# Three output groups instead of four, a pooled part added by VectorE, three tail taps moved from TensorE to VectorE

### What does this kernel compute?

```python
qkv = dwconv(einsum('bchw,oc->bohw', xn, w_qkv), w_dw, None, 1)
q, k, v = split(qkv, 3, axis=1)                       # 8 heads of 24 channels
attn = relu(einsum('bhcn,bhdn->bhcd', qn, kn) * temperature)
LP = relu(concatenate([resize(pool_s(part), (32, 32), 'linear') for s, part in zip((1, 3, 5, 7), quarters(v))]))
HP = concatenate([dwconv3(v[:72]), dwconv5(v[72:144]), dwconv7(v[144:])])
crpe = qn * HP + LP
out = Ch ** -0.5 * einsum('bhcd,bhdn->bhcn', attn, v) + crpe
y = x + einsum('bchw,oc->bohw', out, w_proj)
```

### Which lines change?

VectorE takes the pooled part from PSUM, applies the relu and adds it to the positional part in one operation, for the 128 channels and for the tail; ScalarE's three relus and their buffers go, and so does the output group of the pooled part. The pool sums of both halves are accumulated in one region of PSUM, so that VectorE only multiplies by the mask. Three tail taps move from TensorE to VectorE (22 to 25; GpSimd's 13 are then other taps, TensorE's go from 14 to 11). The inner taps among the Gram blocks stand at blocks 0, 1 and 2 instead of 0, 2 and 4. VectorE makes the attention weights after its operations on the positional part instead of before; TensorE weighs the projection before it spreads the pooled tail. The order of the output groups and some PSUM banks change.

```diff
-V_TAPS, N_G = 22, 13
+V_TAPS, N_G = 25, 13
-GRAM_INNER = (0, 2, 4)
+GRAM_INNER = (0, 1, 2)
...
-        ps.add((1, 5), [("vt", j) for j in range(4)] + [("qkt", b) for b in range(8)] + [("lp", 0, 0), ("lp", 0, 1), ("lp", 1)])
+        ps.add((1, 5), [("vt", j) for j in range(4)] + [("qkt", b) for b in range(8)] + [("lp", 0, 0), ("lp", 0, 1)])
+        ps.add((4,), [("lp", 1)])
...
-        ps.add((4, 5, 1), [("y", 0), ("y", 1), ("y", "tail")])
+        ps.add((6, 7, 5), [("y", 0), ("y", 1), ("y", "tail")])
...
-        SQUARES_AT, POOL_AT, WEIGHTS_AFTER = 14, 10, 3
+        SQUARES_AT, POOL_AT = 16, 13
...
# TensorE: pooling
-                        for hf in HALVES:
-                            blk = j - 1 + 4 * hf
-                            last = mm(acc[0:NPOOL, C * hf:C * hf + C], pool_m[:, blk, :], vtok[:, (j - 1) % 2, C * hf:C * hf + C], start=(j == 1 and hf == 0), stop=(j == 4))
+                        for hf, at, cols in ((0, 0, slice(0, C)), (1, C0, slice(C, C + C1)), (1, 0, slice(C + C1, 2 * C))):
+                            width = cols.stop - cols.start
+                            last = mm(acc[0:NPOOL, at:at + width], pool_m[:, j - 1 + 4 * hf, :], vtok[:, (j - 1) % 2, cols], start=(j == 1 and hf == 0), stop=(j == 4))
...
# TensorE: the end
             spread_pooled()
+            weigh_projection()
             spread_tail()
-            weigh_projection()
-            outputs()
+
+            tail_terms = lambda hf: tail_w[:, hf, :], lambda hf: tails[:, hf, :]
+            terms = lambda hf: wps[:, 0, :], lambda hf: hpd[:, HR * hf:HR * hf + HR, :]
+            y0 = [ps.claim(pe, ("y", hf)) for hf in HALVES]
+            add(*terms, lambda hf: ("lp", 0, hf), start=True)
+            yt = ps.claim(pe, ("y", "tail"))
+            add_tail(lambda hf: wps[:, 0, C0:C], terms[1], start=True)
+            pe.wait_ge(gt_ready, 4)
+            add(lambda hf: gtu[:, :], lambda hf: inside(vv, hf))
+            add_tail(lambda hf: gt_tail[:, :], lambda hf: inside(vv, hf))
+            pe.wait_ge(s_tailw, 2)
+            add(*tail_terms, lambda hf: ("lp", 1), stop=True)
+            add_tail(lambda hf: tail_w[:, hf, C0:C], tail_terms[1], stop=True).then_inc(ps.filled(("y", "tail")), 1)
...
# ScalarE
-            for hf in HALVES:
-                use = ("lp", 0, hf)
-                act.activation(lpr0[:, HT * hf:HT * hf + HT], ps.wait_full(act, use)[:, :], ACT.Relu).then_inc(ps.freed(use), 1)
-            act.activation(lpr1[:, :], ps.wait_full(act, ("lp", 1))[:, :], ACT.Relu).then_inc(ps.freed(("lp", 1)), 1)
...
# VectorE
-            chain.done(dve.tensor_copy(pooled[:, :], ps.wait_full(dve, ("pool",))[0:NPOOL, 0:C]))
-            chain.wait()
-            chain.done(dve.tensor_tensor(pooled[:, 0:C0], ps.bank(("pool",))[0:NPOOL, C + C1:2 * C], pooled[:, 0:C0], ALU.add))
-            chain.done(dve.tensor_tensor(pooled[:, C0:C], ps.bank(("pool",))[0:NPOOL, C:C + C1], pooled[:, C0:C], ALU.add))
-            chain.wait()
-            dve.tensor_tensor(pooled[:, :], pooled[:, :], chmask[:, :], ALU.mult).then_inc(ps.freed(("pool",)), 1)
+            dve.tensor_tensor(pooled[:, :], ps.wait_full(dve, ("pool",))[0:NPOOL, 0:C], chmask[:, :], ALU.mult).then_inc(ps.freed(("pool",)), 1)
...
             for k in range(NV_INNER):
                 for hf in HALVES:
                     inner_tap(k, hf)
-                if k == WEIGHTS_AFTER:
-                    attention_weights()
...
+            dve.wait_ge(inv_ready, 1)
+            dve.wait_ge(taps_i, 2 * NV_INNER)
             for hf in HALVES:
...
                 dve.tensor_tensor(hpd[:, rows, :], image(bank[:, :]), hpd[:, rows, :], ALU.add).then_inc(ps.freed(use), 1)
                 ps.wait_taken(dve, use)
-                dve.scalar_tensor_tensor(hpd[:, rows, :], hpd[:, rows, :], inv[:, 0:1], img[Q0][:, rows, :], ALU.mult, ALU.mult).then_inc(crpe_ready, 1)
+                chain.done(dve.scalar_tensor_tensor(hpd[:, rows, :], hpd[:, rows, :], inv[:, 0:1], img[Q0][:, rows, :], ALU.mult, ALU.mult))
+            attention_weights()
+            chain.wait()
+            for hf in HALVES:
+                rows, use = slice(HR * hf, HR * hf + HR), ("lp", 0, hf)
+                bank = ps.wait_full(dve, use)
+                dve.scalar_tensor_tensor(hpd[:, rows, :], image(bank[:, :]), 0.0, hpd[:, rows, :], ALU.max, ALU.add).then_inc(ps.freed(use), 1)
...
+            bank = ps.wait_full(dve, ("lp", 1))
             for hf in HALVES:
                 own, other = slice(64 * hf, 64 * hf + 64), slice(64 - 64 * hf, 128 - 64 * hf)
-                dve.tensor_tensor(image(tails[other, hf, :]), hpt[0][own, :, :], image(lpr1[own, :]), ALU.add).then_inc(crpe_ready, 1)
+                last = dve.scalar_tensor_tensor(image(tails[other, hf, :]), image(bank[own, :]), 0.0, hpt[0][own, :, :], ALU.max, ALU.add)
+            last.then_inc(ps.freed(("lp", 1)), 1)
```

More of the change, by code:

```diff
@@ L321, in swin_and_channel_attention @@
         products = [h0[:, hf, :] for hf in range(2)] + [hp0[:, HR * hf:HR * hf + HR, :].rearrange("p row col -> p (row col)") for hf in range(2)]
-        hn_flat = hn[:, :, :, :].rearrange("p h b c -> p (h b c)")
-        lpr0, lpr1 = hn_flat[:, 0:N], hn_flat[:, N:N + HT]
         tok = sb("qk_tokens", [128, 2, 3 * 128], F32, l1s)
@@ L395, in swin_and_channel_attention @@
         products_ready, products_added = sem("tail_products"), sem("tail_products_added")
-        taps_i, hp_ready = sem("hp_taps"), sem("hp_sums_ready")
+        taps_i = sem("hp_taps")
         taps_h = [sem("hp_tail_taps0"), sem("hp_tail_taps1")]
@@ L405, in swin_and_channel_attention @@
         gt_ready = sem("weighed_projection_ready")
-        crpe_ready = sem("crpe_ready")
         y_ready = sem("y_ready")
@@ L826, in inner_taps @@
                             last = mm(hp[hf][out:out + C1, :], dn[own, hf, k, :], src[own, dy:dy + HR, dx:dx + W], start=(k == 0), stop=False)
-                return last
+                        if k == len(P_INNER) - 1:
+                            last.then_inc(ps.filled(("hp", hf)), 1)
             def edge_taps(hp, sums):
@@ L883, in gram @@
                         k = INNER_FIRST + GRAM_INNER.index(b)
-                        last = inner_taps(hp, (k,))
-                        if k == len(P_INNER) - 1:
-                            last.then_inc(hp_ready, 1)
+                        inner_taps(hp, (k,))
                     if b >= 1:
@@ L916, in spread_tail @@
                 last.then_inc(ps.filled(("lp", 1)), 1)
-            def outputs():
-                y0, yt = [ps.claim(pe, ("y", hf)) for hf in HALVES], ps.bank(("y", "tail"))
-                def add(weight, src, ready, start=False, stop=False):
-                    for hf in HALVES:
[L925 to L952, removed]
@@ new lines, in add, with add_tail @@
+            def add(weight, src, ready=None, start=False, stop=False):
+                for hf in HALVES:
+                    if ready:
+                        ps.wait_taken(pe, ready(hf))
+                    last = mm(y0[hf][:, :], weight(hf)[:, 0:C0], src(hf), start=start, stop=stop)
+                    if stop:
+                        last.then_inc(ps.filled(("y", hf)), 1)
+            def add_tail(weight, src, start=False, stop=False):
+                for hf in HALVES:
+                    last = mm(yt[64 * hf:64 * hf + 64, :], weight(hf), src(hf), start=start, stop=stop)
+                return last
@@ L954, in _, with inside @@
+            def inside(parts, hf):
+                return parts[:, 2 + HR * hf:2 + HR * hf + HR, 2:2 + W]
             pe.wait_ge(c_first, 16)
@@ L1599, in _ @@
                     inner_tap(k, hf)
-                if k == WEIGHTS_AFTER:
-                    attention_weights()
+            dve.wait_ge(inv_ready, 1)
+            dve.wait_ge(taps_i, 2 * NV_INNER)
             for hf in HALVES:
[L1604 to L1608, removed]
+                rows, use = slice(HR * hf, HR * hf + HR), ("hp", hf)
+                bank = ps.wait_full(dve, use)
                 dve.tensor_tensor(hpd[:, rows, :], image(bank[:, :]), hpd[:, rows, :], ALU.add).then_inc(ps.freed(use), 1)
                 ps.wait_taken(dve, use)
-                dve.scalar_tensor_tensor(hpd[:, rows, :], hpd[:, rows, :], inv[:, 0:1], img[Q0][:, rows, :], ALU.mult, ALU.mult).then_inc(crpe_ready, 1)
+                chain.done(dve.scalar_tensor_tensor(hpd[:, rows, :], hpd[:, rows, :], inv[:, 0:1], img[Q0][:, rows, :], ALU.mult, ALU.mult))
+            attention_weights()
+            chain.wait()
+            for hf in HALVES:
+                rows, use = slice(HR * hf, HR * hf + HR), ("lp", 0, hf)
+                bank = ps.wait_full(dve, use)
+                dve.scalar_tensor_tensor(hpd[:, rows, :], image(bank[:, :]), 0.0, hpd[:, rows, :], ALU.max, ALU.add).then_inc(ps.freed(use), 1)
             dve.wait_ge(products_added, len(G_TAPS))
-            chain.wait()
```

(5 more changed lines are left out.)

### What does the profiler show before the change?

The page is one execution under the profiler, slowest core; times in us unless marked ns, Lnnn a source line. Parts: engine busy times, 40 slices in busy tenths (PEclk is TensorE's granted clock), DMA queues, the critical chain, the costliest instruction groups (busy, mean ns, idle before and its releaser), DMA issues.

```text
span 189.9 us, 3842 instructions; the slowest of 8 cores (188.2 to 190.2 us)
## 1 busy us (share of the span) xinstructions
PE 172.0 (91%) x1454; PEld 126.2 (66%) x1454; DVE 139.1 (73%) x327; ACT 101.9 (54%) x212; POOL 78.3 (41%) x144
## 2 busy tenths in 40 slices
PE   0199899999999999999999789999999998999991
PEld 0198797789789988887898578874367333664220
DVE  0537956399988899697854838999999699939123
ACT  0086464527974968151003463679996977785000
POOL 8010599940803030006102700007997989970000
PEclk9999966999999999999999999999999999999998
DMA  4999100000000000000000000020219400000005
GB/s 135 287 319 306 45 5 0 5 0 3 3 0 3 0 3 0 0 2 0 0 3 0 0 0 0 3 66 3 59 40 203 98 3 2 0 0 0 0 0 166
DMA packets 2627, 8.38 MB, mean 44 GB/s; under 512 B 393, under 2 KB 542, under 8 KB 2610
## 3 DMA queue, kind: packets, MB, share of 16 engines
q1 hardware_dynamic: 2610, 8.15, 15.6%
HBM read 5.17 MB, written 0.79 MB: 31 GB/s over the span
## 4 chain that ended last, share of the span: by engine, by line
PE 78%; ACT 7%; DVE 7%; DMA 3%; issue 1%; POOL 1%; DVEq 0%; ACTq 0%
PE bank L594 70%; DMA X<-in_x 3%; PE bank L671 2%; PE bank L737 2%; DVE gst_n L1279 1%; DVE bst L1314 1%; PE bank L880 1%; ACT v_tokens L1018 1%; ACT nrm L1015 1%; PE bank L657 1%; DVE nc_tail L1341 1%; ACT hp L1207 1%; DVE image L1504 1%; DVE nc_lower L1341 1%; ACT q_tail L1018 1%
## 5 line engine op out<-in xcount | busy, mean ns | idle before, releaser
L594 PE MATMUL bank<-first_constants 128*128 128x128 f32 x108 | 15.3, 297 | 8.6 <-DMA first_constants<-in_first 8.6
L594 PEld LDWEIGHTS bank<-first_constants 128*128 128x128 f32 x108 | 13.9, 207 | 8.7 <-DMA first_constants<-in_first 8.6
L524 POOL TENSOR_TENSOR rs<-ve,neg_half 128x2 f32<-128x2 f32 x12 | 8.5, 705 | 25.5 <-DVE ve L1308 25.1
L575 POOL TENSOR_TENSOR image<-image,h 128x512 f32<-128x512 f32 x8 | 10.0, 1270 | 21.2 <-ACT h L1175 21.2
L1526 DVE SCALAR_TENSOR_TENSOR bank<-vt_padded,first_constants,bank 128x512 f32<-128x512 f32 x19 | 12.8, 744 | 0.0
L1097 ACT ACTIVATE hid<-bank,bias 128x512 f32<-128x512 f32 x12 | 8.1, 684 | 8.3 <-PE bank L594 8.1
L1504 DVE SCALAR_TENSOR_TENSOR image<-raw,first_constants,image 128x512 f32<-128x512 f32 x16 | 10.9, 745 | 0.1
L1015 ACT ACTIVATE h<-X,gnb,grs 128x512 f32<-128x512 f32 x2 | 1.5, 806 | 15.9 <-POOL gnb L517 15.9
L575 POOL TENSOR_TENSOR image<-image,hp 128x512 f32<-128x512 f32 x8 | 10.0, 1272 | 0.0
L585 POOL TENSOR_TENSOR hp_tail<-hp_tail,h 128x512 f32<-128x512 f32 x7 | 9.1, 1299 | 0.7
L594 PE MATMUL bank<-both,w1s 128*128 128x512 f32 x24 | 9.3, 390 | 0.0
(11 more groups left out here) (278 smaller groups left out, 532.8 us busy)
## 6 DMA issues: line engine op xcount, KB each, us to landing
late_constants<-in_late SPq DMA_DIRECT2D x1, 996.0 KB
w_in<-in_w SPq DMA_DIRECT2D x1, 768.0 KB, 10.2
wqkv_in<-in_wqkv SPq DMA_DIRECT2D x1, 704.0 KB, 7.8
wl_in<-in_wl SPq DMA_DIRECT2D x1, 640.0 KB, 14.1
v_edges<-v_padded SPq DMA_DIRECT2D x2, 315.0 KB, 5.3
v_edges<-v_padded SPq DMA_DIRECT2D x2, 288.0 KB, 3.7
X<-in_x SPq DMA_DIRECT2D x1, 512.0 KB, 5.9
out_y<-X SPq DMA_DIRECT2D x2, 256.0 KB, 2.1
```

The costliest lines, as they stand in the source:

```text
L524: chain.done(gp.tensor_tensor(rs[:, h, own], ve[:, h, own], neg_half[:, own], ALU.pow))
L575: gp.tensor_tensor(dst, dst, image(products[n % RING]), ALU.add).then_inc(taps_kq, 1)
L594: return pe.matmul(dst, lhsT, rhs, start=start, stop=stop, skip_group_check=True)
```

### How fast was the old version?

| | us |
|---|---|
| median of 3 runs | 191.87 (191.38 to 193.82) |
| the profiled execution, its own time | 193.32 |
| the profiled execution, span of its slowest core | 190.2 |
| spans of the 8 cores | 188.2 to 190.2 |

### What happened to the run time?

The kernel now needs 2.6% less time.

The changed kernel takes 187.43 us (median of 4 runs, 187.35 to 187.83) beside 192.63 us for the kernel before (median of 4, 191.38 to 193.82); the ratio is 0.9743 with a 95% interval of 0.9698 to 0.9788. The slowest core's span goes from 190.2 to 185.6 us.

The account below looks back on a forecast made before the run. The prediction took TensorE to set the end from the last Gram product on; 2.99 (output group) + 0.38 (relu wait) + 1.3 (three taps) = 4.7 us saved, giving 187.2 us, between 186.2 and 188.9 us.

Parts of the forecast that it names:

- The group of the pooled part: Among the four output groups TensorE runs back to back at the end: removing this one saves 2.99 us.
- The wait for ScalarE's relu: On TensorE, between spreading the pooled values and spreading the tail: 0.38 us saved, because weighing now stands there.
- Three tail taps: Taken from TensorE's fourteen (6.3 us): about 1.3 us saved, counted in full; VectorE pays 2.0 us, within its 2.66 us wait.
- named as a loss: If the squares or the edge copies come late, one to one and a half microseconds of the gain are lost.
- The step that failed: VectorE's attention weights should be ready by the time TensorE has spread the pooled values, so weighing would not wait.
- The four operations on the positional part: On VectorE, now ahead of the attention weights: some 2.9 us, set against its 3.20 us wait for the Gram sums.
- the 3.20 us that VectorE used to wait for the Gram sums: VectorE's earlier wait, set against the positional operations' 2.9 us; shorter pool arithmetic was to give back over a microsecond more.
- The feared case: Weights several microseconds late, TensorE idle before its last 12 us of matmuls and losing its clock: about 196 us; slower 0.03.

### Why was the prediction right, and where it was not?

The prediction was 187.2 us, a gain of 4.7 us; measured were 187.43 us and, on TensorE from its tail taps to the last product, 4.61 us less. The direction and the size were right. One step on VectorE missed, and two smaller terms on TensorE that the sum lacked cancelled, which was luck.

**The main cause: one output group less in the last stretch, which, once begun, TensorE sets alone.** The group of the pooled part was priced at 2.99 us from its row. The output groups take 8.89 us instead of 11.82, 2.93 us less on the median core, and when the changed kernel issued one group twice, TensorE took 2.92 us more and the kernel 190.50 us. That is nearly two thirds of the gain.

**The wait for ScalarE's relu, 0.38 us.** The prediction counted this wait of TensorE as saved. From the spreading of the pooled values to the first output group TensorE takes 4.57 us instead of 4.97, 0.40 us less. The size fits, but by luck: the wait went, and on five of the eight cores the trace shows a new one of 0.14 to 0.35 us, for VectorE's attention weights. On the slowest core it is 0.15 us, and the weighing and the spreading of the tail, in their new order, take 1.51 and 0.97 us from start to start instead of 1.65 and 1.01.

**Three tail taps, 1.3 us.** TensorE's taps are 1.31 us shorter, and with the taps put back in the changed kernel its stretch was 1.32 us longer (188.63 us). The number held, but not for the reason given, that TensorE has nearly no gaps behind its taps, so that they count in full. Moved alone, in the kernel before, they gave only 0.71 us on TensorE's stretch (191.41 us, ratio 0.9929), since TensorE then reaches the edge taps before the edge copies have landed and waits 0.17 to 0.72 us. In the changed kernel that wait makes the stretch 0.34 us longer on the median core, which the prediction had named as a loss but left out of its likeliest case. The Gram blocks, 0.30 us shorter by the new place of the inner taps, were not in the sum, and on the median core they just cancel it. Neither of the two sets the end here. With the inner taps put back the end did not move, and the cores of the changed kernel that waited 0.00 to 0.37 us for the edge copies all took 43.58 to 43.62 us; only those that waited 0.48 and 0.78 us took longer (43.73 and 44.03). The moment at which the last stretch begins is set by VectorE's attention weights, and what leads to them starts at the tail taps as well: with the taps put back, GpSimd waited 1.36 us for a ScalarE product that came behind the copy of the tail taps, and VectorE was held by GpSimd, as the next paragraph shows.

**The step that failed: "the weights should be ready by the time TensorE has spread the pooled values".** They are too late on all eight cores, and they, not TensorE, set when the last 11.4 us of matmuls begin: from the start of that spreading to the weighing TensorE takes 1.95 to 2.28 us, and 1.77 us in the kernel that makes the weights first. The four operations on the positional part ahead of the weights were priced at 2.9 us and take 3.6 us (164.74 to 168.33 us on the slowest core): the two with both tensors in SBUF take 1.20 and 1.04 us instead of 0.75. Placed after the weights, when GpSimd had finished, the same two took 0.75 us each. By an estimate from these rows, at 2.9 us the weights would have been there in time, since they were 0.2 to 0.5 us late. VectorE loses time to GpSimd further ahead too: with one of its taps left out (187.58 us) it came 0.6 us earlier to the operation on the edge sums, and ended it at the same moment, 0.56 us after GpSimd's addition. So the 3.20 us that VectorE used to wait for the Gram sums were used up whole. The page "SBUF — State Buffer" of the Trainium skill, section "Who interferes with whom", says that a VectorE instruction with two SBUF inputs contends with a GpSimd instruction that reads SBUF, and one with at most one SBUF input, outside the 2-port modes, does not. The traces agree: the additions between them, with one input in PSUM, take 0.68 to 0.69 us in every run, with GpSimd at work or not.

**VectorE's new place for the weights.** Putting them after the positional operations was right: with them in front, TensorE waited 0.91 us for the positional part, and its stretch was 0.60 us longer. The times of the kernels (188.12 and 187.43 us) do not separate the two.

**The feared case,** weights several microseconds late, an idle TensorE and a lower clock, did not come: its wait for the weights was 0.35 us at most, and the granted clock stayed at its upper level (2.4 GHz; 1.00 in every stretch from the tail taps on).

### What carries over to other kernels?

At an end where one engine runs without a gap, a removed piece is worth its full length; price it from its own row, and check it by issuing it twice. Further up, a piece taken from that engine counts only as far as the next arrival from elsewhere, here a copy and another engine's result: look at how early each of them is before counting. When work goes to an engine that seemed to have slack, look up what else runs at that moment, since an operation with both inputs in SBUF can cost much more beside a busy GpSimd (here 1.04 to 1.20 us instead of 0.75), and work taken off its engine ahead of it can then gain nothing.

### What did the runs show of the hardware that had not been expected?

Time that VectorE loses to GpSimd appears as a longer busy time, not as an idle time with a releaser. The same 128 x 512 operation with two SBUF inputs took 0.75 us alone and 1.04 to 1.20 us beside GpSimd; the one on the edge sums took from 0.86 to 1.74 us, depending on when in GpSimd's addition it began, and on every core of all eight kernels it ended 0.55 to 0.56 us after that addition. The cost goes both ways: the addition that GpSimd begins while the operation on the edge sums still runs took 1.54 to 1.55 us, the one before it 1.27 to 1.29. GpSimd's recorded spans are rough, so these are less certain than VectorE's.
